# Deferring the wide elementwise work of the mixing stage by one slice

## What was changed

On every engine the elementwise work of slice s-1 is placed in the pass of slice s: on VectorE the normalisation, b_raw and k2 ahead of the mixes and the tile work of slice s, the rates behind them, and the decay product with the bonus a pass later still. ScalarE does the logarithm, the exponentials and the decay of slice s-1 behind the tile copies of slice s and ahead of the hidden activations of slice s+1; in the last pass it does them ahead of the tile copies. The cumulated sums and low1 open a pass on TensorE where they closed it. The square of kk moves from ScalarE to VectorE, and GpSimd's product of b_raw waits for wm in place of b_raw.

```diff
--- before.py
+++ after.py
@@ -459,7 +459,6 @@
         za_sig = sb("za_sig", [P, 2, ST, 2, E])
         mam_k = sb("mam_k", [P, 2, ST, 2, E])
         t0 = sb("t0", [P, ST, E])
-        sq = sb("sq", [P, ST, E])
         t1 = sb("t1", [P, ST, E])
         az, neg = (spare[1].rearrange("p (w b t e) -> p w b t e", w=2, b=2, t=ST)[:, w] for w in range(2))
         k2 = sb("k2", [P, ST, E])
@@ -483,10 +482,9 @@
         hag_done, hag_act, hb_done, hb_act = (sem(n) for n in ("hag_done", "hag_act", "hb_done", "hb_act"))
         rg_done, kv_done, kkk_done, z_done = (sem(n) for n in ("rg_done", "kv_done", "kkk_done", "z_done"))
         rg_read, kv_read, z_read, kk_ready = (sem(n) for n in ("rg_read", "kv_read", "z_read", "kk_ready"))
-        ls_ready, wm_ready, b_ready, wide_done = (sem(n) for n in ("ls_ready", "wm_ready", "b_ready", "wide_done"))
+        ls_ready, wm_ready, wide_done = (sem(n) for n in ("ls_ready", "wm_ready", "wide_done"))
         scan_out = [sem("scan_out0"), sem("scan_out1")]
         dve_link, act_link = sem("dve_link"), sem("act_link")
-        sq_ready = sem("sq_ready")
         zeros = sb("zeros", [ARRAYS - 1, E])
         zero_set, tail_out, tri_set = sem("zero_set"), sem("tail_out"), sem("tri_set")
         cum_done, cum_read, decay_ready = sem("cum_done"), sem("cum_read"), sem("decay_ready")
@@ -547,7 +545,7 @@
                 pool.wait_ge(cum_ready, s + 1)
                 wait(pool, scan_out[par], STORE * half)
                 pool.tensor_tensor(scan[:, par, :, SCAN_Q, :], q_raw[:, par], cum[:, 0], ALU.mult).then_inc(q_scaled, 1)
-                pool.wait_ge(b_ready, s + 1)
+                pool.wait_ge(wm_ready, s + 1)
                 pool.tensor_tensor(scan[:, par, :, SCAN_B, :], b_raw[:], cum[:, 1], ALU.mult)
                 pool.tensor_tensor(scan[:, par, :, SCAN_A, :], kk[:, par], cum[:, 2], ALU.mult)
                 pool.wait_ge(k3_ready, s + 1)
@@ -633,8 +631,11 @@
             low1(0)
             low2(0, range(4))
             hidden(0)
-            low1(1)
             for s in range(SLICES):
+                if s >= 1:
+                    cumulate(s - 1, (s - 1) % 2)
+                if s < LAST:
+                    low1(s + 1)
                 tile(s, 0)
                 if s < LAST:
                     low2(s + 1, range(3))
@@ -642,9 +643,7 @@
                 if s < LAST:
                     low2(s + 1, (3,))
                     hidden(s + 1)
-                cumulate(s, s % 2)
-                if s + 2 < SLICES:
-                    low1(s + 2)
+            cumulate(LAST, LAST % 2)
 
         @block.scalar
         def _(act):
@@ -694,43 +693,40 @@
                     last = act.copy(sums[:, w], ps_cum[w])
                 last.then_inc(cum_read, 1)
 
-            def squares(s, par):
-                act.wait_ge(kk_ready, s + 1)
-                act.activation(sq[:], kk[:, par], ACT.Square, bias=0.0).then_inc(sq_ready, 1)
-
-            def logs(s):
+            def wide(s):
                 chain.done += 1
                 act.wait_ge(act_link, chain.turns + chain.done)
                 wait(act, wm_ready, s)
                 act.activation(ls[:], sig[:], ACT.Ln, bias=0.0).then_inc(ls_ready, 1)
 
-            def exps(s):
                 act.wait_ge(cum_read, s + 1)
                 wait(act, scan_ready, s)
                 act.activation(cum[:, 0], sums[:, 0], ACT.Exp, scale=-RATE, bias=0.0)
                 act.activation(cum[:, 1], sums[:, 0], ACT.Exp, scale=RATE, bias=0.0)
                 act.activation(cum[:, 2], sums[:, 1], ACT.Exp, scale=-RATE, bias=0.0).then_inc(cum_ready, 1)
-
-            def decays(s):
                 act.wait_ge(wm_ready, s + 1)
                 act.activation(wm[:], wm[:], ACT.Exp, bias=0.0).then_inc(decay_ready, 1)
 
             act.wait_ge(w_in, 16 * len(MIX_WEIGHTS))
             lows(0)
             hiddens(0)
-            lows(1)
             for s in range(SLICES):
+                if s >= 1:
+                    copy_sums(s - 1)
+                if s < LAST:
+                    lows(s + 1)
+                if s == LAST:
+                    sig_az(s - 1, (s - 1) % 2)
+                    wide(s - 1)
                 tiles(s, s // 2, s % 2)
-                sig_az(s, s % 2)
-                squares(s, s % 2)
+                if 1 <= s < LAST:
+                    sig_az(s - 1, (s - 1) % 2)
+                    wide(s - 1)
                 if s < LAST:
                     hiddens(s + 1)
-                logs(s)
-                copy_sums(s)
-                exps(s)
-                if s + 2 < SLICES:
-                    lows(s + 2)
-                decays(s)
+            sig_az(LAST, LAST % 2)
+            copy_sums(LAST)
+            wide(LAST)
 
         @block.vector
         def _(dve):
@@ -769,37 +765,36 @@
                 wait(dve, scan_ready, s - 1)
                 dve.tensor_tensor(kk[:, par], ps_kkk.rearrange("p (t e) -> p t e", t=ST), k_raw[:, par], ALU.add).then_inc(kk_ready, 1)
 
-            def norms(s):
-                dve.wait_ge(sq_ready, s + 1)
-                chain(dve.tensor_reduce(per_head(ss), heads(sq[:]), AX_X, ALU.add))
+            def wide_1(s, par):
+                a, ma = za_sig[:, par, :, 1, :], mam_k[:, par, :, 0, :]
+                dve.wait_ge(kk_ready, s + 1)
+
+                chain(dve.tensor_tensor(t0[:], kk[:, par], kk[:, par], ALU.mult))
+                chain(dve.tensor_reduce(per_head(ss), heads(t0[:]), AX_X, ALU.add))
                 chain(dve.tensor_scalar(ss[:], ss[:], TINY, None, ALU.max))
                 inverse_sqrt(dve, chain, rn[:], rt[:], ss[:])
-
-            def rates(s, par):
+                chain(dve.tensor_tensor(heads(kk[:, par]), heads(kk[:, par]),
+                                        per_head(rn).unsqueeze(3).to_broadcast([P, ST, HEADS, HS]), ALU.mult))
+                wait(dve, scan_ready, s)
+                dve.wait_ge(z_read, ST * (s + 1))
+                dve.scalar_tensor_tensor(out=b_raw[:], in0=kk[:, par], scalar=-1.0,
+                                         in1=a, op0=ALU.mult, op1=ALU.mult)
+
+                chain(dve.scalar_tensor_tensor(out=t1[:], in0=ma, scalar=1.0, in1=a, op0=ALU.subtract, op1=ALU.mult))
+                chain(dve.tensor_tensor(t1[:], ma, t1[:], ALU.subtract))
+                chain(dve.tensor_tensor(k2[:], k_raw[:, par], t1[:], ALU.mult))
+
+            def wide_2(s, par):
                 dve.wait_ge(ls_ready, s + 1)
 
                 chain(dve.scalar_tensor_tensor(out=ls[:], in0=ls[:], scalar=-0.5, in1=neg[:, par], op0=ALU.add, op1=ALU.subtract))
                 dve.tensor_tensor(wm[:], ls[:], mam_k[:, par, :, 1, :], ALU.mult).then_inc(wm_ready, 1)
-                dve.tensor_tensor(t0[:], q_raw[:, par],
-                                  faaaa[:].unsqueeze(1).to_broadcast([P, ST, E]), ALU.mult)
-
-            def keys(s, par):
-                a, ma = za_sig[:, par, :, 1, :], mam_k[:, par, :, 0, :]
-
-                chain(dve.scalar_tensor_tensor(out=t1[:], in0=ma, scalar=1.0, in1=a, op0=ALU.subtract, op1=ALU.mult))
-                chain(dve.tensor_tensor(t1[:], ma, t1[:], ALU.subtract))
-                wait(dve, scan_ready, s)
-                chain(dve.tensor_tensor(k2[:], k_raw[:, par], t1[:], ALU.mult))
-                chain(dve.tensor_tensor(heads(kk[:, par]), heads(kk[:, par]),
-                                        per_head(rn).unsqueeze(3).to_broadcast([P, ST, HEADS, HS]), ALU.mult))
-                dve.scalar_tensor_tensor(out=b_raw[:], in0=kk[:, par], scalar=-1.0,
-                                         in1=a, op0=ALU.mult, op1=ALU.mult).then_inc(b_ready, 1)
-
-            def decayed(s):
+                chain(dve.tensor_tensor(t0[:], q_raw[:, par],
+                                        faaaa[:].unsqueeze(1).to_broadcast([P, ST, E]), ALU.mult))
+
+            def wide_3(s, par):
                 dve.wait_ge(decay_ready, s + 1)
                 dve.tensor_tensor(k2[:], k2[:], wm[:], ALU.mult).then_inc(k3_ready, 1)
-
-            def bonuses(s, par):
                 dve.wait_ge(k3_ready, s + 1)
                 chain(dve.tensor_tensor(t0[:], t0[:], k2[:], ALU.mult))
                 chain(dve.tensor_reduce(per_head(rk), heads(t0[:]), AX_X, ALU.add))
@@ -811,22 +806,26 @@
             shift(0)
             mixes(0, range(4))
             shift(1)
-            mixes(1, range(3))
             for s in range(SLICES):
+                if s >= 2:
+                    wide_3(s - 2, s % 2)
+                if s >= 1:
+                    wide_1(s - 1, (s - 1) % 2)
+                if s == LAST:
+                    wide_2(s - 1, (s - 1) % 2)
+                    wide_3(s - 1, (s - 1) % 2)
+                if s < LAST:
+                    mixes(s + 1, range(3))
                 tiles(s, s % 2)
                 if s < LAST:
                     mixes(s + 1, (3,))
+                if 1 <= s < LAST:
+                    wide_2(s - 1, (s - 1) % 2)
                 if s + 2 < SLICES:
```

(12 more changed lines are left out.)

## The computation

```python
xrg, xwa, xk, xv = (xm[0], xm[1], xm[2], xm[3])
r = xrg @ Wr.T
k = xk @ Wk.T
v = xv @ Wv.T
w2 = jnp.tanh(xwa @ decay_w1.T) @ decay_w2
w = -jax.nn.softplus(-(time_decay + w2)) - 0.5
kk = k + jnp.tanh(xk @ kkk_w1.T) @ kkk_w2
kkh = kk.reshape(Bx, Tx, H, HS)
kk = (kkh / jnp.maximum(jnp.linalg.norm(kkh, axis=-1, keepdims=True), 1e-12)).reshape(Bx, Tx, C)
a = jax.nn.sigmoid(time_aaaaa + xwa @ aaa_w1.T @ aaa_w2)
ma = jax.nn.sigmoid(time_misc_a + xwa @ ma_w1.T @ ma_w2)
k = k * ma + k * a * (1.0 - ma)
mk = jax.nn.sigmoid(time_misc_k + xk @ mk_w1.T @ mk_w2)
k = k * jnp.exp(w * mk)
b = -kk * a
```

## Where the time went without the edit

| | |
|---|---|
| median of 3 runs | 1311.78 us (1308.13 to 1313.44) |
| profiled execution, its span | 1313.44 us, 1311.7 us |
| PE, DVE, ACT, POOL busy in the span | 80%, 71%, 30%, 43% |
| first and last product stored for the scan (GpSimd) begin | 276.3 us, 431.3 us |
| 280 to 320 us: PE, DVE, ACT, POOL busy of 40 us | 38.50, 37.47, 29.93, 12.64 us |
| 280 to 320 us: granted clock of TensorE | 0.96 |
| waits, 210 to 430 us: GpSimd for the cumulated factors, for b_raw | 110.2 us, 35.8 us |
| waits, 210 to 430 us: ScalarE for wm, for the hidden projection | 12.5 us, 10.4 us |

### Profiler output for the unedited kernel

The page is one execution under the profiler, slowest core; times in us unless marked ns, Lnnn a source line. Parts: engine busy times, 40 slices in busy tenths (PEclk is TensorE's granted clock), DMA queues, the critical chain, the costliest instruction groups (busy, mean ns, idle before and its releaser), DMA issues. The chain is left out here.

```text
span 1311.7 us, 17052 instructions
## 1 busy us (share of the span) xinstructions
PE 1054.3 (80%) x4544; PEld 751.6 (57%) x4544; DVE 930.3 (71%) x2028; ACT 397.5 (30%) x817; POOL 570.2 (43%) x613
## 2 busy tenths in 40 slices
PE   7999996699997477777777716714999999999994
PEld 6888885466654132232222205513788888888883
DVE  1666676589999599999999958777545554554531
ACT  2333331287777000000000012312444443444431
POOL 0000000013223699999999946426843333333221
PEclk9999997699999799999999966755999999999998
DMA  3322323011212620333320051202534423432112
GB/s 96 89 80 80 88 73 106 1 49 45 76 41 80 114 35 13 49 48 48 48 35 13 8 192 40 80 8 76 206 92 105 121 65 89 129 89 65 25 25 76
DMA packets 108390, 91.91 MB, mean 70 GB/s; under 512 B 55396, under 2 KB 100072, under 8 KB 108200
## 3 DMA queue, kind: packets, MB, share of 16 engines
q1 hardware_dynamic: 91944, 78.54, 21.3%
q0 software_dynamic: 7680, 10.49, 4.9%
q10 hardware_dynamic: 8704, 2.10, 1.0%
HBM read 68.83 MB, written 24.38 MB: 71 GB/s over the span
## 5 line engine op out<-in xcount | busy, mean ns | idle before, releaser
L1737 PE MATMUL ps_ffn<-ffn_w,ffn_xT 128*128 x960 | 235.8, 395 | 3.1 <-DVE ffn_xT L1830 3.1
L1737 PEld LDWEIGHTS ps_ffn<-ffn_w,ffn_xT 128*128 128x128 f32 x960 | 176.5, 190 | 41.1 <-issue 4.1
L979 PE MATMUL ps_scan<-scan_outer,ident 128*128 128x512 f32 x256 | 137.3, 618 | 76.2 <-DVE scan_outer L991 76.2
L1009 DVE TENSOR_TENSOR scan_prod<-ps_scan,scan_vec 128x1024 f32<-128x1024 f32 x128 | 155.4, 1214 | 2.4 <-PE ps_scan L979 2.1
L1836 DVE TENSOR_TENSOR ffn_hid_f<-ps_ffn,ffn_silu 128x512 f32<-128x512 f32 x80 | 55.2, 690 | 127.0 <-PE ps_ffn L1737 75.1
L979 PEld LDWEIGHTS ps_scan<-scan_outer,ident 128*128 128x128 f32 x256 | 43.4, 189 | 159.6 <-DVE scan_outer L991 143.4
L976 PE MATMUL ps_scan<-scan_kv,ident 128*128 128x512 f32 x256 | 131.5, 595 | 0.5 <-POOL scan_kv L933 0.5
L933 POOL TENSOR_TENSOR scan_kv<-scan_vec 128x1024 f32<-128x1024 f32 x64 | 128.8, 2013 | 1.4 <-DMA scan_vec<-scan_rows 1.1
L1757 PE MATMUL ps_ffn<-ffn_w,ffn_hid 128*128 x320 | 122.7, 417 | 2.2 <-DVE ffn_hid L1840 1.2
L1348 ACT ACTIVATE out_sq<-out_yc 128x512 f32<-128x512 f32 x8 | 5.0, 630 | 366.8 <-DVE out_yc L1393 366.8
L1686 POOL TENSOR_TENSOR ffn_words<-ident 128x1 f32<-128x1 f32 x40 | 9.9, 248 | 229.1 <-DVE ffn_y_out L1846 221.2
(11 more groups left out here) (365 smaller groups left out, 2173.7 us busy)
## 6 DMA issues: line engine op xcount, KB each, us to landing
raw<-in_w SPq DMA_DIRECT2D x27, 1024.0 KB, 5.1
scan_vec<-scan_rows SPq DMA_DIRECT2D x28, 320.0 KB, 7.2
tok_xT_in<-in_xT SPq DMA_DIRECT2D x32, 256.0 KB, 2.8
tok_x_in<-in_x SPq DMA_DIRECT2D x32, 256.0 KB, 2.8
scan_rows<-mix_scan SPq DMA_DIRECT2D x8, 768.0 KB, 3.7
scan_rows<-mix_v_raw SPq DMA_DIRECT2D x8, 256.0 KB, 2.1
scan_rows<-mix_scan SPq DMA_DIRECT2D x8, 256.0 KB, 2.2
y_rows<-scan_y ACTq DMA_DIRECT2D x32, 64.0 KB, 5.1
```

The costliest lines, as they stand in the source:

```text
L979: pe.matmul(ps[:, h, :], c.ident[:], outer[:, h, :], start=False, stop=True, skip_group_check=True).then_inc(added[h], 1)
L1009: dve.tensor_tensor(prod[:, tau % 4, h].rearrange("p m (i e) -> p m i e", e=GC), state, vecs, ALU.mult).then_inc(prod_ready[h], 1)
L1737: last = pe.matmul(ps_up[:, s % 2, m, :], xT[:, t % 2, a, k, :], w13[:, bass.ds(slots[t], 1), m, b, k, h * HN:(h + 1) * HN].rearrange("p o ...
```

## On the chip

The kernel now needs 2.9% more time.

The changed kernel takes 1350.35 us (median of 3 runs, 1346.93 to 1353.33; a fourth execution, of 2718 us, was disturbed and is left out) against 1312.61 us: 1.029 times as long, interval 1.0243 to 1.0337, or some 38 us more. The profiled execution took 1347.46 us, its span is 1345.7 us. The two profiled spans differ by 34.0 us only, because the stage happened to begin 3.9 us sooner in the one after; the stage itself is 38 us longer.

A forecast was written before the change was run, and what follows sets the result against it. The prediction took a ring of TensorE and ScalarE, 23.7 us a slice against VectorE's 22.2 us, to bound the mixing stage. 7.5 us for the ring, 5 for the last pass and 4 for the clock gave 16.5 us: 1328 us, range 1316 to 1339.

The forecast's parts named there:

- 7.5 for the ring: Steady mixing passes: TensorE's 13.8 us and ScalarE's 9.8 us close a 23.7 us chain against 22.2 us, 1.5 us in five periods.
- 5 for the last pass: Last mixing pass: slice 7's tile copies wait for slice 6's decay, then TensorE's second tile follows; an estimated 5 us more.
- 4 for the clock: Mixing stage: TensorE idles about 4 us a slice, so its granted clock, 0.96, may fall; slower matmuls add an estimated 4 us.
- the fourth term: Mixing stage: no time was added for VectorE passes stretched beside GpSimd; they were named only as possibly shrinking.
- VectorE sets the pace before, and the square costs its length: Mixing stage: VectorE takes 22.19 us a slice before; the added square, like a 0.69 us operation, makes some 22.9 us by work alone.
- The way to a faster kernel: Mixing stage: slack removes lost handovers and shrinks stretched VectorE passes, period near 21.5 us, time 1306 us; faster had chance 0.05.

## Review

### Why it became slower, and why the prediction fell short

**The main cause.** The deferred work was put where it closes a ring, a chain of steps in which each waits for the one before: ScalarE's logarithm, VectorE's rates and next mix beside ScalarE's exponentials, decay and hidden activations, then TensorE's first projection (low1) and two tiles, ScalarE's copies of them and the next logarithm. The ring is longer than VectorE's work, and two costs hang on it. The period of a slice went from 22.2 to 27.2 us, 25 us over the five steady passes. The runs divide it, the two costs taken away one after the other. With GpSimd's products cut to two columns and TensorE's wait filled with repeated matmuls the period was 23.6 us, 1.3 us over that of before: the ring itself. Without the repeated matmuls it was 25.75 us: 2.2 us for TensorE's low clock. With GpSimd's products whole it is 27.2 us: 1.5 us for VectorE's passes stretched beside GpSimd. The remaining 13 us are the deferral's own: slice 0's last product starts 61.3 us into the stage in place of 47.8 us, and nothing behind it gives that back. 13.4 + 24.9 - 0.1 = 38.2 us, and the kernel measured 38 us more.

These shares depend on what they are compared with. The kernel before pays for GpSimd's products too: with them cut its period was 21.2 us. Like with like, the ring is then 2.4 us, the low clock 2.2 us and what the change added by the products 0.4 us of the 5 us. In whole times: with the products cut in both kernels and the wait filled in the changed one, 1322.8 against 1300.7 us, so 22 us for the ring and the deferral; 12 us for the low clock (1334.9 against 1322.8 us); and 3.5 us for the products, whose cut won 15.4 us in the changed kernel and 11.9 us in the one before. Taken away in the other order the two costs share a little differently: the repeated matmuls alone gave 1.7 us a period, and cutting the products after them 1.9 us.

**What failed, in the terms of the sum.** The prediction had 16.5 us: 7.5 for the ring, 5 for the last pass, 4 for the clock and nothing for VectorE beside GpSimd. The runs and traces give 7, 13, 11 and 7 us. The ring was right; the last pass and the clock were sized at less than half, and the fourth term was missing.

**VectorE sets the pace before, and the square costs its length.** Right. The square alone, moved in the kernel before, made it 1317.7 us and the period 22.96 us, 0.72 us more.

**A ring of ScalarE and TensorE of 23.7 us closes: 7.5 us.** Right, in its parts and its sum, once the two costs below are taken away. The prediction added 13.8 us of TensorE and 9.8 us of ScalarE; in the changed kernel with TensorE's wait filled and GpSimd's products cut the period was 23.57 us. With the products whole the last link was another: VectorE's mix pass, and not ScalarE's hidden activations, released low1. In the changed kernel the wait of 4.4 us for low1 and the wait of 1.6 us for the logarithm on VectorE show that neither engine sets the pace by its work.

**TensorE's clock may fall: 4 us in all.** The mechanism was right and the size was off; the prediction named no row for it. At 2.2 us in each of five periods the term should have been about 11 us. After 4.4 us without work, low1 and the matmuls behind it ran with a granted clock of 0.50, the lower level, 1.2 GHz:

```profile
318.60:323.00 4.40, 4.36 (x10) 3.53 (x11) 4.30 (x5) 0.84 (x2) 2.88 (x2) 0.50 0.00 0
```

and low1 with the first tile took 9.7 to 9.9 us in place of 6.7 us, in each of the five steady passes. Sixteen repeated matmuls in the wait gave 2.2 us a period back where GpSimd's products were cut. The Trainium skill, "TensorE: Matmul & The Clock Gate", section "Part 1: The HAM clock gate", says that the clock passed to the array depends on how busy it has just been; the 0.50 behind the wait and the 1.00 with the wait filled agree. The trace before already showed the price: at 299.88 us its TensorE had idled 1.5 us, the granted clock over the next 4 us was 0.59, and a group soon behind took 1.91 us for 1.03 us.

```profile
299.88 1.34 PE L609 MATMUL ps_mix<-mix_w_r,mix_xm 128*128 128x256 f32 x4 [1.50 <-ACT gate L676]
...
301.86 1.91 PE L615 MATMUL ps_mix<-mix_w_k,mix_xm 128*128 128x256 f32 x4
```

**No term for VectorE beside GpSimd.** This step was missing; it is worth 7 us in the five periods over the ring's own sum, which held no stretched pass. The prediction named the stretched passes only as something that might shrink. They grew, from about 1.2 to 3.3 us a slice (the stretched passes of one period in each trace), and moved to a worse place: the deferral starts GpSimd's products at the moment when VectorE makes the mix that releases low1, and that pair took 2.85 us for 0.88 us. With the products cut, the period fell by 1.5 us in the changed kernel and by 1.0 us in the one before, so that against the kernel before the added cost is only 0.4 us a period; of the 1.5 us about 0.7 are the later release (6.1 us behind the logarithm in place of 5.4; with VectorE's shift placed ahead of the rates, so that other passes were stretched instead, the period was 25.7 us as well), the rest came with a low clock that then lasted shorter in some of the passes. Passes that read PSUM were untouched: in the kernel before, where some of them run beside GpSimd's products, all 64 passes that read the low-rank mix took 0.472 to 0.486 us. The Trainium skill, "SBUF — State Buffer", section "SBUF: two separate sides", says that a VectorE operation with two SBUF inputs and a GpSimd operation that reads SBUF take turns at one pair of ports, each for a whole instruction. The traces agree: passes of 0.69 us with two SBUF inputs that start early in a GpSimd product last 1.27 to 1.75 us, and 0.86 to 0.92 us near its end.

**The last pass is serial: 5 us.** Wrong in cause and in size. What comes late is 13 us. The prediction blamed the order of the last pass, in which slice 6's deferred work goes ahead of slice 7's tile copies. That order is not the cause: with the last pass in the order of the others the kernel took 1347.8 us, no different. Deferral by a slice leaves one slice's elementwise work more behind the last tiles, in either order. By tile ends: the last tile ends 33.8 us behind the last one of the slice before, in place of 18.2 us, and the work behind it is 2.4 us shorter, together 13 us. Neither the low clock nor the stretched passes make it up: with the products cut in both kernels and the wait filled in the changed one, slice 0's last product still started 58.8 us into the stage, against 44.8 us. No run took back the deferral itself, so that these 13 us are its price is read from the traces and not isolated. The prediction does not list what its 5 us were made of; in that pass TensorE waited 8.7 us for ScalarE's copies, and the last tile took 8.4 us in place of 6.0 us.

**The way to a faster kernel was slack from the deferral.** It did not come. The slack that was there (TensorE waits of 1 to 2 us) was worth less than the wait that the new order made. Moving the hidden activations (and VectorE's shift) ahead of the deferred work, the obvious repair, made 1364.9 us, because a second ring through VectorE's order closes at 29.8 us: the mixes of the next slice stand behind the deferred work there.

### What to carry to other kernels

When work is deferred by one turn on engines with queues in order, write down the ring: what each deferred step waits for, what stands behind it in its queue, and what that releases; the longest ring sets the period, and here its sum from the old trace, 23.7 us, was met by the run without the other two costs, 23.6 us. Then ask of every new wait what it does to the clock of TensorE behind it and which engines now run at the same moment, since those two costs together were at least as large as the ring's own excess, whichever way they are counted (3.7 against 1.3 us a period, or 2.6 against 2.4 us like with like). And count the turn that is filled at the start and drained at the end: with 8 slices, 13 us had to be earned here before the deferral could pay.

### What the runs showed of the hardware

- Sixteen matmuls a pass whose result is only written again made the kernel 12 us faster with GpSimd's products cut (1322.8 against 1334.9 us), because they stood in a wait of 3.9 us. With the products whole it was 7 us (1343.5 against 1350.4 us), and there the intervals of the two ratios overlap.
- With VectorE's shift placed ahead of the rates, after waits of the same 3.9 us, the low clock (0.50 granted) lasted longer in one pass than in the next: the groups behind low1 took 1.91, 1.06 and 1.61 us in one pass and 1.61, 0.59 and 1.03 us in the next.
- A GpSimd product of 1.3 us holds up even a VectorE pass of 32 elements a partition: in the kernel before, one such pass, started 0.1 us behind the product, took 1.18 us in place of 0.19 us.
